# Attention with the outputs finished in PSUM: queries scaled with the keys, values added by an identity product

### What is the reference?

```python
qkv = x @ w_qkv + b_qkv
q, k, v = (qkv[0], qkv[1], qkv[2])
q = _l2norm(q)
k = _l2norm(k)
dconv_v = conv_general_dilated(v, w_dconv, ...)          # over 9 tokens, one filter a head
attn = jnp.einsum('nhld,nhle->nhde', k, v)
out = 0.5 * v + INV_PI * jnp.einsum('nhld,nhde->nhle', q, attn)
out = _l2norm(out)
out = out + dconv_v
out = out @ w_proj + b_proj
```

### What was edited?

The queries are scaled by their inverse norms in one pass with the keys, ahead of their transposes. The values are added to the outputs by a product with the identity matrix in the same PSUM accumulation. The mask of the key-value products has 2/pi in place of 1/pi, so that the sum is twice `out`. The squares and the final scaling read the outputs from PSUM. TensorE's list has the transposes of the queries later and those of the next unit's input earlier.

```diff
--- before.py
+++ after.py
@@ -1785,7 +1785,7 @@
         rows_out = s.sb("rows", [P, 2, PT, ROW1])
         ps = s.pb("ps", [P, 8, 512])
         names = ("bn", "sd", "rb", "xn", "Tx", "xT", "QK", "qk", "sq", "ssq", "rt", "kn", "V", "v", "Tq", "qT", "at",
-                 "am", "dc", "o", "o2", "osq", "oss", "ro", "on", "To", "cT", "pr", "h4", "bn2", "sd2", "rb2", "x4",
+                 "am", "dc", "o", "osq", "oss", "ro", "on", "To", "cT", "pr", "h4", "bn2", "sd2", "rb2", "x4",
                  "T4", "x4T", "lg", "lgc")
         S = {n: s.sem(n) for n in names}
         s_ld, s_sy = [s.sem(f"ld{n}") for n in range(4)], [s.sem(f"sy{n}") for n in range(4)]
@@ -1872,8 +1872,8 @@
 
             def out_squares(n):
                 if there(n):
-                    act.wait_ge(S["o2"], n + 1)
-                    act.activation(osq[:, :, :], on[:, :, :], ACT.Square).then_inc(S["osq"], 1)
+                    act.wait_ge(S["o"], n + 1)
+                    act.activation(osq[:, :, :].rearrange("p t c -> p (t c)"), bank(6), ACT.Square).then_inc(S["osq"], 1)
 
             def out_roots(n):
                 if there(n):
@@ -1935,7 +1935,7 @@
         @block.gpsimd
         def _(pool):
             pool.memset(eps[:, :], 1e-5).then_inc(s_const, 1)
-            pool.memset(mask[:, :], 1.0 / PI)
+            pool.memset(mask[:, :], 2.0 / PI)
             pool.memset(before[:, :], 1.0)
             for n in (UT, PT):
                 pool.memset(reset[n][:, :, :], 1.0)
@@ -2035,9 +2035,9 @@
                     dve.wait_ge(S["rt"], n + 1)
                     dve.reciprocal(rr[:, n % 2, :, :], rr[:, n % 2, :, :])
                     dve.drain()
-                    kk = by_head(qk[:, :, C:2 * C])
+                    both_qk = by_head(qk[:, :, :])
                     dve.wait_ge(S["sq"], n + 1)
-                    dve.tensor_tensor(kk, kk, bc(rr[:, n % 2, :, NH:2 * NH], 3, HD), ALU.mult).then_inc(S["kn"], 1)
+                    dve.tensor_tensor(both_qk, both_qk, bc(rr[:, n % 2, :, :], 3, HD), ALU.mult).then_inc(S["kn"], 1)
 
             def attention(n):
                 if there(n):
@@ -2045,15 +2045,6 @@
                     dve.tensor_tensor(am[:, :, :], bank(2, 1).rearrange("p (b n) -> p b n", n=P),
                                       bc(mask[:, :], 1, UB), ALU.mult).then_inc(S["am"], 1)
 
-            def outputs(n):
-                if there(n):
-                    dve.wait_ge(S["o"], n + 1)
-                    dve.tensor_tensor(by_head(on[:, :, :]), bank(6).rearrange("p (t h e) -> p t h e", e=HD, h=NH),
-                                      bc(rr[:, n % 2, :, 0:NH], 3, HD), ALU.mult)
-                    dve.drain()
-                    dve.scalar_tensor_tensor(on[:, :, :], v[:, n % 2, :, :], 0.5, on[:, :, :], ALU.mult,
-                                             ALU.add).then_inc(S["o2"], 1)
-
             def out_sums(n):
                 if there(n):
                     dve.wait_ge(S["osq"], n + 1)
@@ -2064,8 +2055,8 @@
                     dve.wait_ge(S["ro"], n + 1)
                     dve.reciprocal(ro[:, :, :], ro[:, :, :])
                     dve.drain()
-                    oo = heads(on[:, :, :])
-                    dve.tensor_tensor(oo, oo, bc(ro[:, :, :].rearrange("p t h -> p (t h)"), 2, HD), ALU.mult)
+                    dve.tensor_tensor(heads(on[:, :, :]), bank(6).rearrange("p (a e) -> p a e", e=HD),
+                                      bc(ro[:, :, :].rearrange("p t h -> p (t h)"), 2, HD), ALU.mult)
                     dve.drain()
                     dve.wait_ge(S["dc"], n + 1)
                     oo = by_head(on[:, :, :])
@@ -2192,7 +2183,6 @@
             def step(a, b, c, e):
                 stats2(e)
                 q_and_k(b, 0)
-                outputs(c)
                 factors(e, S["sd2"], ba2, rb2, nb2, S["rb2"])
                 placed(group_ending(e - 1))
                 out_sums(c)
@@ -2256,6 +2246,7 @@
             def transpose_q(n):
                 if there(n):
                     pe.wait_ge(S["v"], n + 1)
+                    pe.wait_ge(S["kn"], n + 1)
                     transposes(2, lambda t: qk[:, t, 0:C], S["Tq"])
 
             def attention(n):
@@ -2275,7 +2266,8 @@
                     if n >= 1:
                         pe.wait_ge(S["h4"], n)
                     for t in range(UT):
-                        last = pe.matmul(tile(6, t), cols(qT[:, :], t), am[:, t // 2, :], start=True, stop=True)
+                        pe.matmul(tile(6, t), cols(qT[:, :], t), am[:, t // 2, :], start=True, stop=False)
+                        last = pe.matmul(tile(6, t), k["ident"][:, :], v[:, n % 2, t, :], start=False, stop=True)
                     last.then_inc(S["o"], 1)
 
             def conv(n, some):
@@ -2348,11 +2340,11 @@
                 transpose_out(c)
                 transpose_norm(e)
                 project(c)
-                transpose_q(b)
                 logits(e)
                 conv(b, range(0, 4))
+                transpose_q(b)
+                transpose_input(a)
                 attention(b)
-                transpose_input(a)
 
             for n in range(LAST):
                 step(n, n - 1, n - 2, n - 3)
```

### Where does the old version spend its time?

The page is one execution under the profiler, slowest core; times in us unless marked ns, Lnnn a source line. Parts: engine busy times, 40 slices in busy tenths (PEclk is TensorE's granted clock), DMA queues, the critical chain, the costliest instruction groups (busy, mean ns, idle before and its releaser), DMA issues. The chain is left out here.

```text
span 1743.6 us, 21954 instructions
## 1 busy us (share of the span) xinstructions
PE 1351.5 (78%) x7148; PEld 976.3 (56%) x7148; DVE 1069.2 (61%) x2344; ACT 759.2 (44%) x1511; POOL 885.7 (51%) x685
## 2 busy tenths in 40 slices
PE   3589999999789975854998855787773079999993
PEld 2356666667445534543666635776662047777762
DVE  4779999997498956986333325888985123333321
ACT  1247777776777742234333213544433033343330
POOL 6736666665323210001588860006356727778777
PEclk9879999999898976976999987989895589999997
DMA  7921111111001117902445431012111135554322
GB/s 66 62 49 47 51 51 52 51 37 51 11 25 49 49 61 132 164 0 52 87 86 98 86 51 39 28 34 65 51 62 57 57 85 86 84 80 75 69 45 26
DMA packets 178463, 105.09 MB, mean 60 GB/s; under 512 B 50853, under 2 KB 166850, under 8 KB 178370
## 3 DMA queue, kind: packets, MB, share of 16 engines
q1 hardware_dynamic: 137922, 74.17, 16.8%
q0 software_dynamic: 40448, 29.78, 14.2%
HBM read 58.60 MB, written 48.12 MB: 61 GB/s over the span
## 5 line engine op out<-in xcount | busy, mean ns | idle before, releaser
L2451 POOL DMA_INDIRECT out_dram<-mo_yo,mo_ids x160 | 250.1, 1563 | 93.4 <-issue 51.7
L258 DVE SCALAR_TENSOR_TENSOR cnx_y<-top_hT,tok_cw,cnx_y 128x1012 f32<-128x1012 f32 (+2 forms) x192 | 252.0, 1351 | 4.9
L1970 POOL DMA_INDIRECT table<-att_rows,att_sloti x128 | 128.7, 1005 | 220.1 <-DVE att_rows L2183 182.0
L2466 ACT ACTIVATE mo_hs<-mo_psh,mo_b 128x512 f32<-128x512 f32 x160 | 109.9, 687 | 187.1 <-PE mo_psh L2518 187.1
L2518 PE MATMUL mo_psh<-mo_xT,mo_w 128*128 128x512 f32 x320 | 147.1, 603 | 8.1 <-DVE mo_gw L2475 3.5
L2529 PE MATMUL mo_pso<-mo_w,mo_hs 128*128 128x128 f32 x1280 | 149.6, 275 | 1.2 <-DVE mo_yo L2486 1.2
L1600 POOL DMA_INDIRECT moe_xg<-xrows,top_idx x64 | 62.0, 969 | 173.9 <-POOLq L42 150.9
L2529 PEld LDWEIGHTS mo_pso<-mo_w,mo_hs 128*128 128x128 f32 x1280 | 146.2, 192 | 1.9 <-DVE mo_yo L2486 1.4
L466 POOL TENSOR_TENSOR cnx_g<-cnx_ss,top_half 128x8 f32<-128x8 f32 x32 | 73.5, 2298 | 136.9 <-ACT cnx_junk L398 136.9
L2482 DVE TENSOR_TENSOR mo_yo<-mo_pso,mo_b 128x512 f32<-128x512 f32 x40 | 27.6, 691 | 184.3 <-DMA out_dram<-mo_yo,mo_ids 154.1
L559 PE MATMUL cnx_ps<-cnx_gl,cnx_w2s 128*128 128x256 f32 x512 | 137.9, 397 | 2.3 <-POOL cnx_w2s L483 2.3
(11 more groups left out here) (399 smaller groups left out, 2952.8 us busy)
## 6 DMA issues: line engine op xcount, KB each, us to landing
cnx_inv<-inv SPq DMA_DIRECT2D x32, 512.0 KB, 3.7
table<-sel_empty SPq DMA_DIRECT2D x8, 1370.0 KB, 21.6
mo_xg<-table SPq DMA_DIRECT2D x40, 274.0 KB, 3.0
moe_w<-L_ffn_w_dram SPq DMA_DIRECT2D x32, 256.0 KB
ybuf<-cnx_gl SPq DMA_DIRECT2D x8, 512.0 KB, 3.2
xrows<-cnx_gl SPq DMA_DIRECT2D x8, 512.0 KB, 3.3
att_h<-ybuf SPq DMA_DIRECT2D x8, 512.0 KB, 4.8
out_dram<-att_h SPq DMA_DIRECT2D x8, 512.0 KB, 3.2
```

The lines of the kernel that those rows point to most:

```text
L258: last = dve.scalar_tensor_tensor(dst[:, :, a:b], src[:, :, a + o:b + o], w["cw"][:, n // NU, t:t + 1], dst[:, :, a:b], ALU.mult, ALU.add)
L1970: pool.indirect_dma_start(table, bass.IndirectOffsetOnAxis(ap=sloti[:, m % 2, q, t:t + 1], axis=0), rows_out[:, m % 2, t, :], None).then_i ...
L2451: pool.indirect_dma_start(out, bass.IndirectOffsetOnAxis(ap=ids[:, i, t:t + 1], axis=0), yo[:, p.u, t, :], None, bounds_check=T - 1, oob_i ...
L2466: act.activation(hs[:, p.u, m, :], psh[:, m, :], ACT.Gelu, bias=b1[:, p.e, m:m + 1])\
```

### How fast was the old version?

| what | value |
|---|---|
| time, median of 3 runs | 1728.7 us (1722.61 to 1734.86) |
| the profiled execution's own time | 1745.3 us |
| its span | 1743.6 us |
| granted TensorE clock, mean | 0.894 |
| busy over the span: PE, DVE, ACT, POOL | 1351.5, 1069.2, 759.2, 885.7 us |
| 1190 to 1220 us: PE, DVE, ACT busy of 30 us | 25.78, 26.15, 16.12 us |
| 1220 to 1250 us: PE, DVE, ACT busy of 30 us | 22.04, 26.82, 10.89 us |

### Did it help?

Slower: a run takes 4.0% more time than it did.

| | before | changed |
|---|---|---|
| time, median (lowest to highest) | 1731.8 us (1722.6 to 1737.6) | 1804.5 us (1791.0 to 1810.6) |
| ratio, 95% interval | | 1.0395 (1.0348 to 1.0442) |
| span of the profiled execution | 1743.6 us | 1808.9 us |
| granted TensorE clock, mean | 0.894 | 0.877 |
| key-scaling pass of the first unit to the last sum of squared outputs | 237.9 us | 304.7 us |

The direction was forecast; the size was not: 1776 us was predicted, with 1795 us as the upper end.

The account below looks back on a forecast made before the run. VectorE was taken to bound the attention stage, busy about 26 of every 30 us. Chain 52 us plus wider pass 10, less about 10 given back, was put at +50, a little taken off: 1776 us, between 1755 and 1795.

Parts of the forecast that it names:

- What the chain costs: Attention stage, VectorE waiting for key-value products: 6.7 us for five units, about 8.2 for two, 2.4 for the last: 52 us.
- five links: Query transposes 1.1, query copy 1.0, normalization 3.2, input transposes 1.1, key-value products 2.05; with hand-overs about 8.8 us, not 2.1.
- The wider scaling pass: VectorE's key scaling becomes twice as wide: 1.2 us more on 1.23 per unit, 10 us in all.
- What is given back: Time saved by removing two VectorE passes over the outputs, 1.22 and 1.23 us a unit: about 10 us in all.
- the whole 2.9 us: Saving from the removed passes, kept fully three times, where placing of routed rows follows and VectorE is behind everything.
- A little off for idle time that the longer step absorbs: Small unsized deduction from the +50 us sum, for idle time absorbed by the longer step.

### Why the prediction had the direction right and the size too small

The kernel went from 1731.8 to 1804.5 us, where 1776 us had been forecast, and 1795 at most.

**The main cause was found: a serial chain made by the order, worth 52 to 57 of the 67 us that the attention stage lost.** The change makes the query transposes wait for the scaled keys. ScalarE copies the transposed queries, and only behind that normalizes the next unit (3.17 us); TensorE puts that unit's input transposes ahead of the key-value products. From the end of the scaling to the masking of the products it took 10.8 us in a unit of the changed kernel where it had been 2.1, and VectorE's wait there went from 8.0 to 71.8 us over eight units. With the waits and TensorE's order changed alone and the old arithmetic kept, that wait was 71.3 us and the stage 57.0 us longer. With the new arithmetic in the old order (and the queries left unscaled) the wait was 11.3 us and the stage 14.5 us longer, 52.3 less than with the whole change. With the normalization moved ahead of the query copy, and nothing else, 34.9 of the 66.8 us came back.

**What the chain costs was undersized: 52 us predicted, 63.8 measured** (the idle time of VectorE before the masking, 8.0 to 71.8). The prediction summed five links at the durations of the kernel before, with hand-overs 8.8 us from scaled keys to finished products. The step that failed is that it took TensorE's links at full clock, though the same chain leaves TensorE idle for 4.1 us during the query copy and the normalization. In one unit of the changed kernel, the granted clock was 0.50 (1.2 GHz) in that idle time and behind it, and the input transposes took 1.97 us for 1.04, the key-value products 3.62 for 2.05. With 24 idle transposes put into the gap these took 1.09 and 1.95, the wait fell from 71.8 to 58.5 us and the stage by 13.3: about the 11.8 us that this term missed, and more than the 9.5 by which the time lay above the range. The Trainium skill, "TensorE: Matmul & The Clock Gate", section "What's actually happening", says that the gate passes one of two rates, 1.2 or 2.4 GHz, by how busy the engine has been; by that rule, the trace agrees, with 0.50 in this gap and 1.00 later in the same unit.

**The wider scaling pass: 10 us predicted, 8.5 measured** (9.8 us of busy time became 18.3). A pass of 1024 elements takes 1.23 us and one of 2048 takes 2.29, not twice as long: twice the elements in one instruction cost less than two instructions. The Trainium skill, "VectorE: DVE Perf Modes", section on the TRN2 errata, gives (N+151)/0.96 ns for a float32 addition of two tensors, 2291 ns at 2048; the trace agrees with 2292 ns for a product.

**What is given back: 10 us predicted, about 1 measured.** This is the second term that was mis-sized. The two removed VectorE passes and the short idle times before them were 22.9 us. VectorE's wait for the squares took back 11.4 (4.4 to 15.8). Eight identity products now stand ahead of the squares, and in a kernel without them, which leaves the values out, 8.9 us of it went away. A new wait of 2.13 us for the second half of the query-key products took back 10.7 in five steps. It stood there without the identity products too, so it looks like time that the removed passes had filled; this is read from the traces and not tested by itself. That leaves 0.8. The prediction had the whole 2.9 us kept in each of three steps, where the placing of routed rows follows, and little elsewhere. The two passes are 2.45 us a step, so the three steps kept 7.4; the other five did not keep a little but lost 6.6.

**"A little off for idle time that the longer step absorbs" was right.** VectorE's waits for the first half of the query-key products fell from 7.6 to 2.1 us, with the order changed alone as with the whole change, so 5.5 us were absorbed. The prediction's own terms add up to 52 + 10 - 10 = 52 us; it wrote 50, and its 1776 us is 47 above the kernel before. The measured terms are 63.8 + 8.5 - 0.8 - 5.5, which is 66.0 us, and the stage grew by 66.8. VectorE is the engine on which all of them lie end to end, so its waits add up to the time. The medians of all runs moved by 72.7 us; no trace here explains the 6 us between that and the stage.

**Even without the chain the change did not pay in the arrangement tried.** The arithmetic alone, with a spare tile so that the query transposes need not wait, had a ratio of 1.0077 (1.0049 to 1.0104). It removes 22.9 us of passes and short waits, and adds 8.5 of scaling, 11.4 of waiting for the squares, 11.6 of waiting for the query-key products and 3.3 of waiting for the key-value products: 11.9 of the 14.5 us that its stage lost.

### What carries over to other kernels?

When a change makes one operation wait for another, walk every engine's fixed list from there: what stands behind the waiting entry waits too, needed or not, and here an unrelated normalization on ScalarE became the longest link. Then look at the idle time that the new chain gives TensorE and price what follows it at half clock as well as at full. A pass taken off the busiest engine is worth only the part that its next wait does not take back: here about 1 of 22.9 us.

### What did the runs show of the hardware that was not expected?

TensorE's clock came back on transposes alone: in the kernel with 24 added transposes, which stand behind the eight query transposes, the granted clock was 0.50 for the first 2.3 us of them and 0.98 in the next microsecond, with no other work on the engine. And adding this work to TensorE made the attention stage shorter, 291.4 against 304.7 us.
